# A four-layer graph network on one core: prep joined to the first node stage, softmax weights in PSUM, tables stored by node, and the ends of the last layers in parts

## The chip, the cores and the metric

One Trainium2 chip, one core of it. The metric is the device time of one execution in microseconds. The profiled execution is one of the kernel's own, so its trace is set against its own time. Engines: PE (TensorE), DVE (VectorE), ACT (ScalarE), POOL (GpSimd), SP (SyncE, which here only issues DMAs). A name with q (SPq, ACTq) is an engine's queue.

## The reference

3125 nodes with 128 numbers each, 50000 edges sorted by destination. Each layer works on h = relu(layernorm(x)); the last one on h of the layer before it.

```python
# layer 0, for each of 3 relations r
h = x @ W[r]; score = leaky_relu(a_s[src] + a_d[dst]); alpha = softmax over a node's edges of type r
out += softmax(rel_w)[r] * (segment_sum(alpha * h[src], dst) + bias[r])
# layer 1, for each of 5 ratings r
out += segment_sum(where(edge_type == r, (x @ W_r.T)[src], 0), tgt)          # out starts as x @ W0.T
# layer 2
out = relu((sqrt_d_inv * segment_sum(scaled[ts], hs)) @ weight.T)
# layer 3, two transformer convolutions
q, k, v = x @ Wq + bq, x @ Wk + bk, x @ Wv + bv
ea = exp(alpha - amax[dst]); a = ea / max(segment_sum(ea), 1e-16)[dst]
h = relu(segment_sum(a * v[src], dst) + x @ Ws + bs)                          # alpha = q[dst] . k[src] / sqrt(32)
return x + h                                                                # x after layer 2, h of the second convolution
```

## The kernel before, in words

Nodes lie in 25 tiles of 128 (NT), edges in slots of 128 that belong to one node tile each, eight slots to a group (G). A block (`nc.Block`) holds one program for each engine; a barrier of all engines stands between blocks. The order inside a block is written out by hand, with semaphores between engines. `Chain` (`do(...)`) makes an engine wait for its own last instruction. The blocks, in order, with what bounds them in time:

1. **prep** (L218 to L386). SP loads dst and builds `edge_tab`, ACT loads x. DVE works out where each tile's edges begin (the bounds, L314 to L354; through PE's matmul L274), and from them the indices for twelve gathers R0 (L264, POOL) of edge rows, and eleven R3 for the later layers. It computes bn_stats of x (L357), waits for R0, and makes the slots: index and code of each edge (L360 to L365), PE transposes them (L280), DVE copies them out (L372 to L375), and works out the offsets (L376 to L386) that `l0_edges` reads as registers. SP stores dl0.
2. **n0**, a `node_stage` (L426 to L523), used for n1, n2, t0n and t1n too. DVE finishes the norm (L408 to L419, with ACT's sqrt L493), ACT makes relu(norm(x)) (L424), PE transposes tiles in quads of four (L521), DVE copies each quad out of PSUM (L480), PE multiplies it by the weights (L514), and DVE and ACT copy products out (L535, L534; in layer 3 DVE adds the bias, L1814). SP stores runs of quads to a table in DRAM (`RUNS` = 0-3, 3-5, 5-7; L631): for layer 0 one store for each of 3 relations in rows of 132 floats (528 B), for layer 1 one for each of 5 ratings in rows of 512 B. The block ends when they have landed. In n0 POOL issues the gathers R3 (L390), and DVE then copies ND (L626).
3. **l0_edges** (L693 to L1264). POOL gathers the rows of the sources into a ring of 9 groups (L726; from the tenth group on it waits for PE's sums, `s_sum`). ACT makes one-hots (L770, L774, L783, L789), PE looks up the destination's scores (L849) and sums weighted rows (L866). DVE computes scores (`scores`, L1058 to L1062), multiplies rows by weights (`weigh`, L1069) and adds sums into the accumulator (`flush`, L1075). Five groups make a chunk, of which there are 12: at each chunk's end DVE finds the maxima (`scan`, L1086, and L1116 to L1128), ACT takes the exp (L801, L802) and copies the weights into the five groups' ring rows, beside the gathered 128 numbers (L806, `s_wc`), and DVE folds the sums of the weights (`rank_sums`, L1134 to L1141). Between, DVE sorts edges for later layers (L1165, L1166) in pieces.
4. **n1**, then **e1** (gather and sum of layer 1, POOL L1351), layer 2's scaled stage, **e2**, **n2**, **t0n**, **t0e** (transformer edges, `l3_edges` from L1550, POOL L1559), **t1n**, **t1e**, and a block `finish` (L1273) that stores x.
5. At the end of t0e and t1e `combine` (L1825 to L1837) divides `hid` by the sums and adds the skip part: denominators (L1829, L1830), two passes over 128 x 3200 (L1832, L1833), and a relu (L1835) or the relu added to x (L1837). t0n and t1n load their weights at their start (`prep_sp` of `l3_layer`).

`weigh` and the copies of the weights:

```python
for j in range(GC0):                          # ACT, at a chunk's end
    a.activation(ring_b[..][:, :, D:D + LW0], E_b[c % 2][:, j * G:(j + 1) * G, :], ACT.Copy).then_inc(s_wc, 1)
v.wait_ge(s_wc, m + 1)                        # DVE, weigh(m)
v.tensor_tensor(vq, vq, bc(rows[:, :, D:D + H].unsqueeze(3), [P, G, H, C]), ALU.mult).then_inc(s_wt, 1)
```

## Time and profile before

| | |
|---|---|
| three runs | 3296.59, 3305.16, 3306.45 us, median 3305.16 |
| profiled execution | 3294.66 us, its span 3292.8 us |
| granted clock of TensorE | 0.727 in the mean |
| busy | PE 1730.2 (53%), DVE 1978.4 (60%), ACT 1575.5 (48%), POOL 2081.3 us (63%) |
| prep and n0 | 0 to 112.2 us |
| l0_edges | 112.2 to 848 us |
| n1, e1 | 849.7 to 914.7, to 1451 us |
| layer 2's scaled stage, e2, n2 | to 1472, 2009, 2023.5 us |
| t0n, t0e | 2024 to 2065.7, to 2654 us |
| t1n, t1e | 2654.8 to 2691.1, to 3284 us |
| finish | 3284 to 3292.8 us |

The span is the time from the first to the last instruction of the profiled execution; 1.9 us of its time lie around it. Busy shares are means over stages with different bounds, so what a change is worth is read at the place of the change, in the timeline: each row there is one instruction or several like it, its start, its duration, and in brackets how long its engine stood idle before it and what ended that.

### The profile page before, as it was taken

The numbers are of one execution on the slowest core, as the hardware profiler recorded it, in microseconds if no ns is written. First come the engines' busy times: TensorE is split into PE (matmuls) and PEld (weight loads), VectorE is DVE, ScalarE is ACT, GpSimd is POOL, SyncE is SP. The second block draws the span as 40 slices with busy tenths as digits, with TensorE's granted clock in tenths as the row PEclk, the third lists the DMA queues.
The fourth block names the chain that finished last, engine by engine and source line by source line (L and its number), as shares of the span: only waits on it lengthen the run. The fifth ranks groups of instructions, "written<-read, shape, count | busy, mean of one in ns | idle before, by whom it ended". The sixth has DMA issues, their size and how long they took to land. (4 is left out here: it accounts for less than half of the span.)

```text
span 3292.8 us, 37389 instructions
## 1 busy us (share of the span) xinstructions
PE 1730.2 (53%) x9926; PEld 1430.6 (43%) x9926; DVE 1978.4 (60%) x5423; ACT 1575.5 (48%) x3077; POOL 2081.3 (63%) x2164
## 2 busy tenths in 40 slices
PE   1255665756556666643333335365565554556554
PEld 1244654645434444423333333354554433445443
DVE  5767678867677777741111114367667655766765
ACT  0144755743379888820000001376676515667663
POOL 3567777770067777747777771677777327777770
PEclk9656767767788888876565657687787776777776
DMA  3532333332232222211122113444454234444440
GB/s 90 105 82 67 85 79 76 83 74 72 76 85 53 53 53 53 53 50 53 52 53 53 53 52 40 142 134 129 128 138 127 57 93 130 130 127 137 128 127 28
DMA packets 176426, 279.98 MB, mean 85 GB/s; under 512 B 52488, under 2 KB 105985, under 8 KB 176231
## 3 DMA queue, kind: packets, MB, share of 16 engines
q0 software_dynamic: 82992, 199.20, 23.6%
q1 hardware_dynamic: 92400, 76.80, 8.7%
q8 instruction: 96, 1.57, 0.2%
q10 hardware_dynamic: 838, 1.60, 0.2%
q14 instruction: 100, 0.81, 0.1%
HBM read 253.05 MB, written 25.20 MB: 84 GB/s over the span
## 5 line engine op out<-in xcount | busy, mean ns | idle before, releaser
L1351 POOL DMA_INDIRECT A<-tab,A x832 | 789.4, 949 | 457.9 <-issue 253.0
L1559 POOL DMA_INDIRECT A<-tab,i x832 | 792.9, 953 | 428.1 <-issue 250.7
L1384 PE MATMUL ps<-A 128*128 128x128 f32 x1664 | 348.3, 394 | 515.8 <-DMA A<-tab,A 511.2
L726 POOL DMA_INDIRECT A<-tab,A x465 | 474.3, 1020 | 191.7 <-issue 140.8
L1384 PEld LDWEIGHTS ps<-A 128*128 128x128 f32 x1664 | 321.3, 296 | 551.8 <-issue 551.8
L1406 DVE TENSOR_SCALAR A<-iota_row,A 128x128 f32<-128x128 f32 x416 | 89.9, 306 | 432.0 <-PE ps L1384 419.2
L1648 PE MATMUL ps<-A 128*128 128x132 f32 x1664 | 267.6, 326 | 147.7 <-ACT A L1596 138.7
L1648 PEld LDWEIGHTS ps<-A 128*128 128x128 f32 x1664 | 246.8, 231 | 191.1 <-issue 190.7
L1630 PE MATMUL ps<-A 128*128 x1664 | 268.2, 328 | 54.3 <-ACT A L1579 52.8
L1630 PEld LDWEIGHTS ps<-A 128*128 128x128 f32 x1664 | 252.4, 240 | 65.4 <-issue 62.2
L493 ACT ACTIVATE SM<-SM 128x25 f32<-128x25 f32 x3 | 0.7, 225 | 566.7 <-DVEq L414 566.7
L1590 ACT ACTIVATE A<-iota,dlT 128x128 f16<-128x128 f16 x832 | 252.8, 386 | 0.0
L578 ACT ACTIVATE A<-A,ones 125x416 f16<-125x416 f16 x400 | 218.3, 628 | 46.8 <-PE ps L585 46.0
L1694 DVE TENSOR_TENSOR A<-A,ps 128x1024 f32<-128x1024 f32 x104 | 126.8, 1220 | 180.4 <-DMA A<-tab,i 152.2
L573 ACT ACTIVATE A<-A 125x416 f16<-125x416 f16 x400 | 218.3, 628 | 24.7 <-DMA A<-sort_dram 23.1
L1709 DVE TENSOR_TENSOR hid<-hid,ps 128x1152 f32 x104 | 140.5, 1351 | 105.2 <-PE ps L1648 105.2
L1406 DVE TENSOR_SCALAR A<-iota_row,dlT 128x128 f32<-128x128 f32 x416 | 126.7, 305 | 126.3 <-PE ps L1388 87.8
L866 PE MATMUL ps<-A 128*126 128x137 f32 x944 | 157.0, 332 | 29.2 <-DVE A L1069 27.6
L585 PE MATMUL ps<-A 125*128 125x416 f16 x800 | 168.7, 370 | 6.0 <-ACT A L578 6.0
L866 PEld LDWEIGHTS ps<-A 128*126 128x126 f32 x944 | 151.1, 235 | 40.6 <-issue 38.3
L1616 ACT ACTIVATE A<-A 40x512 f32<-40x512 f32 x22 | 13.8, 629 | 304.0 <-DVE SM L1751 304.0
L1575 ACT ACTIVATE A<-A,iota_p 128x1024 bf16<-128x1024 bf16 x104 | 117.8, 1133 | 84.6 <-DMA A<-dl_dram 84.6
(419 smaller groups left out, 3658.3 us busy)
## 6 DMA issues: line engine op xcount, KB each, us to landing
A<-dl_dram SPq DMA_DIRECT2D x104, 256.0 KB
A<-tab,A POOLq DMA_INDIRECT x1297, 2.5
hid<-dl_dram SPq DMA_DIRECT2D x59, 256.0 KB, 3.4
A<-tab,i POOLq DMA_INDIRECT x832, 2.8
tab<-A SPq DMA_DIRECT2D x5, 768.0 KB, 7.4
A<-tab SPq DMA_DIRECT2D x9, 384.0 KB, 6.3
tab<-A SPq DMA_DIRECT2D x2, 1536.0 KB, 5.9
tab<-A SPq DMA_DIRECT2D x5, 512.0 KB, 6.6
```

The source lines that it names most:

```text
L573: a.activation(mid[k][0:EP, :], iota_ns[0:EP, :], ACT.Abs, bias=phi[:, e:e + 1], scale=-1.0).then_inc(signal, 1)
L578: a.activation(buf[k][0:EP, LW:LN], mid[k][0:EP, :], ACT.Relu, bias=ones[0:EP, 0:1], scale=-1.0).then_inc(signal, 1)
L585: last = pe.matmul(out, t[0:EP, half_ * P:(half_ + 1) * P], t[0:EP, LW:LN], start=False, stop=False, skip_group_check=True)
L726: g.indirect_dma_start(out=ring_b[n % NR0][:, k, 0:WA0], out_offset=None, in_=tab0, in_offset=bass.IndirectOffsetOnAxis(ap=i0[:, s:s + 1], ...
L866: last = pe.matmul(flat[:, ds(offs[k], RWD)], oh_b[m % 2][:, k * Q0:(k + 1) * Q0], ring_b[m % NR0][:, k, :], start=False, stop=False, skip ...
L1351: g.indirect_dma_start(out=rows_b[n % 4][:, k, :], out_offset=None, in_=table, in_offset=bass.IndirectOffsetOnAxis(ap=idx[:, s:s + 1], axis=0)
L1384: last = pe.matmul(psf[:, ds(tiles[k], P)], oh_b[n % 2][:, k * P:(k + 1) * P], rows_b[n % 4][:, k, :], start=False, stop=False, skip_group ...
L1406: ins = v.tensor_scalar(oh_b[n % 2][:, k * P:(k + 1) * P], iota_row[:, :], loc[:, s:s + 1], None, ALU.is_equal)
L1559: g.indirect_dma_start(out=rows_b[n % NROW][:, k, :], out_offset=None, in_=tab3, in_offset=bass.IndirectOffsetOnAxis(ap=i3[:, s:s + 1], ax ...
L1590: ins = a.activation(gap_b[:, k * P:(k + 1) * P], iota16[:, :], ACT.Abs, bias=dlT[:, m * G + k:m * G + k + 1], scale=-1.0)
L1630: last = pe.matmul(LOOK[n % 2][:, k * P:(k + 1) * P], oht_b[n % 2][:, k * P:(k + 1) * P], QSf[:, ds(tiles[k] * 2, D)], start=True, stop=True)
L1648: last = pe.matmul(flat[:, ds(offs[k], VW)], oh_b[m % 2][:, k * P:(k + 1) * P], val_b[m % NVAL][:, k, :], start=False, stop=False, skip_gr ...
```

## The change

- **Prep and n0 are one block** (`start=True`). The functions of prep are called inside `node_stage`: on DVE `start_v` with bn_stats, the norm, the sums over W, `bounds_v`, the quads, then `slots_v`; on POOL R0's gathers and right behind them R3's; on PE the bounds' matmul between the second quad's transposes and the first products, and the slots' transposes at the end; on SP dst, the weights, `edge_tab`, the tables, dl0. `offsets_v`, the eleven operations on one partition, opens `l0_edges`.
- **Weights in PSUM.** ACT copies a chunk's weights for `weigh` into PSUM bank 6 (`EW`), once DVE has done the chunk's rank sums there (`s_scr`), and `weigh` reads them from there, waiting once a chunk (`s_ew`). The copies into the ring stay, for PE's sums, which wait for `s_wc` now.
- **Tables by node.** `tab0` has rows [node, relation] of 136 floats and `tab1` [node, rating] of 128, so that one store of 1632 B or 2560 B rows does for a run of quads. Indices become src * 3 + type and src * 5 + type. `RUNS` is 0-1, 1-3, 3-5, 5-7 in all node stages.
- **Layer 3.** The first convolution's weights are loaded in n2, the second's at the end of t0e. The first one's combine moves into t1n, by quads: two ahead, then quad q + 2 behind the copy of quad q, and the copy takes the relu along.
- **The end.** The last combine is done in four parts, and SP stores each part of x behind it, in t1e's block. `finish` is gone.

```diff
-        with nc.Block() as block: ...
+        def start_sp(sp): ...          # start_v, bounds_v, slots_v, offsets_v, start_pe, bounds_pe, slots_pe alike
...
-                do(v.scalar_tensor_tensor(I0f[0:RW0], t3f, float(NP), srcf, ALU.mult, ALU.add))
+            do(v.scalar_tensor_tensor(I0f[0:RW0], srcf, float(NREL), t3f, ALU.mult, ALU.add))
...
-        RUNS = ((0, 3), (3, 5), (5, 7))
+        RUNS = ((0, 1), (1, 3), (3, 5), (5, 7))
...
                 def _(v):
                     do = Chain(v, s_c)
+                    if start:
+                        start_v(v, do)
                     if norm:
-                        norm_stats_v(v, do, s_var, s_std, have=have)
-                    if not norm:
+                        norm_stats_v(v, do, s_var, s_std, have=start)
+                    if before_v:
+                        before_v(v, do, 0, s_h)
+                        before_v(v, do, 1, s_h)
+                    elif not norm:
                         v.nop().then_inc(s_h, len(QUADS))
                     if prep_v:
                         prep_v(v, do, s_wd, s_pw, s_pwc)
                     v.nop().then_inc(s_w, 1)
+                    if start:
+                        bounds_v(v, do)
                     for q, tiles in enumerate(QUADS):
                         v.wait_ge(s_ht, q + 1)
-                        v.tensor_copy(A3[:, 512 * q:512 * q + P * len(tiles)], ps[:, 4 + q % 3, 0:P * len(tiles)]).then_inc(s_htc, 1)
+                        to, got = A3[:, 512 * q:512 * q + P * len(tiles)], ps[:, 4 + q % 3, 0:P * len(tiles)]
+                        if before_v:
+                            v.tensor_scalar(to, got, 0.0, None, ALU.max).then_inc(s_htc, 1)
+                            if q + 2 < len(QUADS):
+                                before_v(v, do, q + 2, s_h)
+                        else:
+                            v.tensor_copy(to, got).then_inc(s_htc, 1)
                         if q:
                             evacuate(v, "v", q - 1)
                     evacuate(v, "v", len(QUADS) - 1)
+                    if start:
+                        slots_v(v, do)
...
         def l0_table_sp(sp, s_st, tiles):
-            for r in range(NREL):
-                store_rows(sp, s_st, tab0[r * NP:(r + 1) * NP, :], HN[:, :, r, :], tiles, WA0)
+            store_rows(sp, s_st, tab0.rearrange("(n r) w -> n (r w)", r=NREL), HNf, tiles, NC0)
...
                             a.wait_ge(s_e1, 2 * c + 2)
+                            a.wait_ge(s_scr, c + 1)
+                            a.activation(EW, E_b[c % 2][:, :, 0:H], ACT.Copy).then_inc(s_ew, 1)
                             for j in range(GC0):
...
                         pe.wait_ge(s_wt, m + 1)
+                        pe.wait_ge(s_wc, m + 1)
...
-                        v.wait_ge(s_wc, m + 1)
-                        v.tensor_tensor(vq, vq, bc(rows[:, :, D:D + H].unsqueeze(3), [P, G, H, C]), ALU.mult).then_inc(s_wt, 1)
+                        j = m % GC0
+                        if j == 0:
+                            v.wait_ge(s_ew, m // GC0 + 1)
+                        v.tensor_tensor(vq, vq, bc(EW[:, j * G:(j + 1) * G, :].unsqueeze(3), [P, G, H, C]), ALU.mult).then_inc(s_wt, 1)
...
                             weights(c)
                             rank_sums(c)
+                            v.nop().then_inc(s_scr, 1)
...
-            for r in range(NRAT):
-                store_rows(sp, s_st, tab1[r * NP:(r + 1) * NP, :], T1[:, :, r * D:(r + 1) * D], tiles, D)
+            store_rows(sp, s_st, tab1.rearrange("(n r) w -> n (r w)", r=NRAT), T1, tiles, NRAT * D)
...
+                    if l == 0:
+                        l3_weights_sp(sp, 1, s_w3)
+                    else:
+                        for k, (a, b) in enumerate(PARTS):
+                            sp.wait_ge(s_x, k + 1)
+                            c = min(b, FULL)
+                            sp.dma_start(out[a * P:c * P, :].rearrange("(t p) d -> p t d", p=P), x[:, a:c, :]).then_inc(s_out, 16)
+                        sp.dma_start(out[FULL * P:N, :], x[0:REST, FULL, :]).then_inc(s_out, 16)
...
-                    combine(v, do)
+                    if l == 1:
+                        denominators_v(v, do)
+                        for a, b in PARTS:
+                            do(messages_v(v, do, a, b))
+                            xs, hs = x[:, a:b, :], hid[:, a:b, :]
+                            v.scalar_tensor_tensor(xs, hs, 0.0, xs, ALU.max, ALU.add).then_inc(s_x, 1)
```

How the instructions stand in a row, at three places.

ACT at the kernel's start, after the change (x's two loads, the table load of the square root, the norm and relu):

```order
L238 DMA x<-in_x_dram 128x24x128
L240 DMA x<-in_x_dram 53x128 [waits s_pad]
L524 ACT_TABLE_LOAD [waits n0_var]
L524 ACTIVATE SM<-SM 128x25 [waits s_x]
L432 ACTIVATE hid<-x,SM 128x128 [waits n0_var]
L432 ACTIVATE hid<-x,SM 128x128 x11
```

Before, the load stood at the head of n0's block and waited for nothing; now it stands behind the wait for the variance.

ACT at the end of layer 0's first chunk, before:

```order
L801 ACTIVATE PR<-PR 120x4 [waits k0_x1]
L802 ACTIVATE A<-A 128x320
L806 ACTIVATE A<-A 128x8x8 [waits k0_e1]
L806 ACTIVATE A<-A 128x8x8 x4
L770 ACTIVATE hid<-hid,iota_p 128x1024 [waits k0_dl0]
```

and now:

```order
L838 ACTIVATE PR<-PR 120x4 [waits k0_x1]
L839 ACTIVATE A<-A 128x320
L842 ACTIVATE ps<-A 128x160 [waits k0_scr,k0_e1]
L845 ACTIVATE A<-A 128x8x8 x5
L807 ACTIVATE hid<-hid,iota_p 128x1024 [waits k0_dl0]
```

The copy into PSUM (L842) stands ahead of the ring copies and of the next one-hots, and waits for DVE's rank sums (`k0_scr`) as well as for the exp.

DVE at the end of t0e and the start of t1n, before (the combine, then t1n's quad copies L480 and evacuations L1814):

```order
L1829 TENSOR_SCALAR SM<-SM 128x100
L1830 RECIPROCAL SM<-SM 128x100
L1832 TENSOR_TENSOR hid<-hid,SM 128x3200
L1833 TENSOR_TENSOR hid<-hid,A 128x3200
L1835 TENSOR_SCALAR hid<-hid 128x3200
L1550 UNCONDITIONAL_BRANCH
L468 UNCONDITIONAL_BRANCH
L480 COPY A<-ps 128x512 x2
L1814 TENSOR_TENSOR A<-ps,A 128x2x256 x4
L480 COPY A<-ps 128x512
L1814 TENSOR_TENSOR A<-ps,A 128x2x256 x4
```

and now:

```order
L1583 TENSOR_SCALAR SM<-SM 128x100
L1584 RECIPROCAL SM<-SM 128x100
L1589 TENSOR_TENSOR hid<-hid,SM 128x512
L1590 TENSOR_TENSOR hid<-hid,A 128x512
L1589 TENSOR_TENSOR hid<-hid,SM 128x512
L1590 TENSOR_TENSOR hid<-hid,A 128x512
L503 TENSOR_SCALAR A<-ps 128x512
L1589 TENSOR_TENSOR hid<-hid,SM 128x512
L1590 TENSOR_TENSOR hid<-hid,A 128x512
L503 TENSOR_SCALAR A<-ps 128x512
L1589 TENSOR_TENSOR hid<-hid,SM 128x512
L1590 TENSOR_TENSOR hid<-hid,A 128x512
```

The whole passes are cut into quads, and the relu pass is gone into the copy L503; each quad's two small passes stand between copies.

## Rows read from the trace of the kernel before

**Rows 1.** Timeline, first two blocks (start us, us, engine line operation).
```profile
14.14 0.37 DVE L314 CAST A<-A 128x400 f32<-128x400 int32 x1 [6.33 <-DMA A<-in_dst_dram,A]
...
28.41 0.99 POOL L264 DMA_INDIRECT A<-edge_tab,A  x1 [19.53 <-DVE A L348]
...
31.41 4.93 DVE L357 BATCH_NORM_STATS2 SM<-x 128x6 f32<-128x128 f32 x25
...
42.55 0.98 POOL L264 DMA_INDIRECT A<-edge_tab,A  x1 [0.31 <-issue]
...
46.38 2.56 DVE L360 CAST A<-A 120x4608 f32<-120x4608 int32 x1 [10.04 <-DMA A<-edge_tab,A]
...
59.10 0.66 DVE L372 CAST A<-ps 128x480 int32<-128x480 f32 x1 [2.94 <-PE ps L280]
...
66.50 1.28 ACT L493 ACT_TABLE_LOAD   x1 [65.73 <-PEq L218]
...
72.96 0.56 DVE L616 TENSOR_TENSOR A<-A 128x384 f32<-128x384 f32 x1 [4.20 <-DMA SM<-in_L_gnn_rel_w_dram]
...
76.13 0.69 DVE L480 COPY A<-ps 128x512 f32<-128x512 f32 x1
...
112.21 0.96 DVE L939 CAST A<-A 120x1536 f32<-120x1536 int32 x1 [12.85 <-PEq L451]
```

**Rows 2.** Windows: us, busy per engine, PEclk, DMA share, GB/s; start, n1, t0n.
```profile
12.00:14.00 2.00, 0.00 (x0) 0.00 (x0) 0.00 (x0) 0.00 (x0) 0.00 (x0) 1.00 0.04 14
908.00:910.00 2.00, 0.00 (x0) 0.00 (x0) 0.00 (x0) 0.00 (x0) 0.00 (x0) 0.50 0.99 285
2063.00:2064.00 1.00, 0.00 (x0) 0.00 (x0) 0.00 (x0) 0.00 (x0) 0.00 (x0) 0.84 0.96 347
```

**Rows 3.** Waits of DVE, 240 to 746 us: total, times, longest.
```profile
DVE A L1058 <- DMA A<-tab,A: 18.5, 5, 7.4
```

**Rows 4.** Groups of POOL, 240 to 745 us: busy, mean ns, idle before.
```profile
L726 POOL DMA_INDIRECT A<-tab,A x383 | 382.1, 998 | 123.6 <-issue 116.4 <-PE ps L866 7.1
```

**Rows 5.** Timeline of layer 0: gathers, chunk border, weigh.
```profile
289.16 1.32 POOL L726 DMA_INDIRECT A<-tab,A  x1 [0.30 <-issue]
...
715.43 0.19 DVE L1058 COPY A<-ps 128x32 f32<-128x32 f32 x1 [7.44 <-DMA A<-tab,A]
...
733.90 0.84 ACT L806 ACTIVATE A<-A 128x64 f32<-128x64 f32 x5
...
736.91 1.25 DVE L1069 TENSOR_TENSOR A<-A 128x1024 f32<-128x1024 f32 x1 [1.45 <-issue]
...
739.41 1.97 POOL L726 DMA_INDIRECT A<-tab,A  x1 [0.30 <-issue]
```

**Rows 6.** Timeline of layer 3's first edge stage: PSUM operand and gather.
```profile
2189.81 1.22 DVE L1703 TENSOR_TENSOR A<-A,ps 128x1024 f32<-128x1024 f32 x1 [1.55 <-issue]
...
2190.56 0.95 POOL L1559 DMA_INDIRECT A<-tab,i  x1 [0.30 <-issue]
```

**Rows 7.** Timeline of n1's end.
```profile
901.98 9.08 SPq L631 DMA_DIRECT2D tab<-A  x6
```

**Rows 8.** Timeline from t0e's combine to t1n's end.
```profile
2643.67 0.21 DVE L1829 TENSOR_SCALAR SM<-SM 128x100 f32<-128x100 f32 x1
...
2651.78 1.83 DVE L1835 TENSOR_SCALAR hid<-hid 128x3200 f32<-128x3200 f32 x1
2661.04 0.69 DVE L480 COPY A<-ps 128x512 f32<-128x512 f32 x1 [7.43 <-DMA A<-in_L_gnn_bs_dram]
...
2665.96 0.69 DVE L1814 TENSOR_TENSOR A<-ps,A 128x512 f32<-128x512 f32 x1 [0.17 <-PE ps L514]
...
2687.43 0.36 SPq L631 DMA_DIRECT2D tab<-A  x1
```

**Rows 9.** Timeline of the kernel's end.
```profile
3280.09 3.49 DVE L1837 SCALAR_TENSOR_TENSOR x<-hid,x 128x3200 f32<-128x3200 f32 x1
...
3284.51 3.49 SPq L1277 DMA_DIRECT2D out_dram<-x  x1
```

More of the change, by code:

```diff
@@ new lines, in start_pe, with bounds_pe, slots_pe @@
+        def start_pe(pe):
+            pe.wait_ge(s_lc, 1)
+            pe.matmul(ps[:, 7, 0:EP], ones[0:EP, :], diagA[0:EP, 0:EP], start=True, stop=True).then_inc(s_ps, 1)
+        def bounds_pe(pe):
+            pe.wait_ge(s_lc, 2)
+            pe.matmul(ps[:, 3, 0:P], ones[:, :], diagA, start=True, stop=True).then_inc(s_ps, 1)
+        def slots_pe(pe):
+            pe.wait_ge(s_row, 1)
+            for q, Q in enumerate((I0f, CODE)):
+                for b in range(NB0):
+                    pe.transpose(ps[:, 4 + q, b * RB0:(b + 1) * RB0], Q[0:RB0, b, :], ident[0:RB0, 0:RB0])
+            for b in range(NB0):
+                last = pe.transpose(ps[0:1, 6, b * RB0:(b + 1) * RB0], tnc0[0:RB0, b:b + 1], ident[0:RB0, 0:RB0])
+            last.then_inc(s_tr, 1)
@@ L466, in _ @@
                             table_sp(sp, s_st, range(QUADS[q0][0], QUADS[q1 - 1][-1] + 1))
+                    if start:
+                        slots_sp(sp)
                 @block.vector
@@ L483, in _ @@
                     evacuate(v, "v", len(QUADS) - 1)
+                    if start:
+                        slots_v(v, do)
                     if after_v:
@@ L490, in _ @@
                 def _(a):
+                    if start:
+                        start_act(a)
                     if norm:
@@ L504, in _ @@
                 def _(pe):
+                    if start:
+                        start_pe(pe)
                     if prep_pe:
@@ L524, in _ @@
                             pe.wait_ge(s_w, 1)
+                        if start and q == 1:
+                            bounds_pe(pe)
                         if q:
@@ L529, in _ @@
                     products(len(QUADS) - 1)
+                    if start:
+                        slots_pe(pe)
         def copy_to(dst):
@@ L1266, in build @@
         node_stage("n0", [[(W0c.rearrange("p r w -> p (r w)"), NC0, "va"[t % 2], copy_to(HNf[:, t, :]))] for t in range(NT)],
[L1267 to L1268 removed]
+                   prep_v=l0_prep_v, prep_sp=l0_prep_sp, table_sp=l0_table_sp, after_v=l0_after_v, start=True)
         l0_edges()
[L1271 to L1278 removed]
         end_layer()
@@ L1544, in l3_edges @@
             s_dl = [sem(f"{tag}_dl{k}") for k in range(2)]
+            s_w3, s_x, s_out = (sem(f"{tag}_{n}") for n in ("w3", "x", "out"))
             def window(m):
```

407 lines of the change are left out of this document (196 added, 211 removed).

## The prediction

> **What bounds the kernel now.** I read the page first. POOL is the busiest engine, 2081 us of a span of 3292.8, and nearly all of it is the issuing of indirect gathers; but no engine is over 63%, so the averages settle nothing. I then read the timeline at the borders between blocks, where the busy engine changes, and in layer 0 the chain between POOL, DVE and ACT. The change leaves the edge stages of layers 1, 2 and both of layer 3 as they are (914.7 to 1451, 1472 to 2009, 2065.7 to 2654 and 2691 to 3284), so I count nothing there.
>
> - *Start, 0 to 112.2 us.* [rows 1] is the timeline of the first two blocks, in the order of time. One chain runs through them: the bounds of the edges on DVE (14.14 to 31.4), twelve gathers R0 (28.41 to 43.53), 10.04 us in which DVE waits for them, the slots, PE's transposes, the offsets to the barrier at 66; then the norm of the nodes from nothing, the products, and 12.85 us of waiting for the tables to be stored. The node stage needs x, and DMA traffic fell to 14 GB/s by 12 to 14 us [rows 2], so x lay in SBUF long before: the two blocks stand one after the other and need not.
> - *Layer 0, 112.2 to 848.3 us.* DVE waits for gathered rows (x L1058 on DMA) 18.5 us in five stretches, the longest and last of them ending at 715.43 [rows 3, 5]: up to there POOL bounds the stage in these stretches, after it DVE, ACT and PE do.
> - *POOL's own gathers.* 383 of them take 998 ns in the mean [rows 4], but 0.94 us undisturbed. Where one starts beside `weigh` (L1069, both operands in SBUF) it takes from 1.32 to 1.97 [rows 5]. Beside L1703 of layer 3, the same shape with one operand in PSUM, it stays at 0.95 [rows 6].
> - *Borders of layers 1 and 3, and the end.* [rows 7 to 9] show waits for stores, for weights, and for one output transfer issued after all work is done.
>
> **The change, part by part.**
>
> *A. Prep and node stage in one block.* The new chain on DVE, with the durations of [rows 1]: x down at 13.9 at the latest [rows 2], I take 15.0, since W's loads now go beside it; 25 bn_stats 4.93, to 19.9; the norm, which takes 2.2 us before (from 66.53 on), plus ACT's table load of 1.28, issued ahead of the wait before and behind it now by the order, to 23.4; the sums over W (L616 to L622), 72.96 to 75.98, 3.0 again, to 26.4; the bounds, 14.14 to 31.37, 17.2, to 43.6; the quads of copies and products, 76.13 to the end at 98.6, 22.4, to 66.0; the slots and PE's transposes, 46.38 to 59.10, 12.7, to 78.7; three copies of 0.66, and L626's 0.78, to 81.6; the barrier, 0.5. So l0_edges starts at 82.1 and not at 112.2: -30.1. Off the path: R0 can start at 26.4 + 13.2 (L314 to L348) = 39.7 and is down by 59 (twelve at 1.285, last landing 3.7), before the slots at 66.0; R3, eleven more, ends on POOL at 70 and lands at 73; the stores come from 55 on at the pace of before and end by 72 to 75, the store of dl0 at 77.5 or so. All lie under DVE's 78.7, and so does the 12.85 us wait for stores, most of which is gone. If this cover fails, R3's 14 us on POOL are late next, then the stores. The eleven offset operations (61.16 to 65.98, 4.9 us with their gaps) go to the head of l0_edges, where DVE works without a pause from 112.21 to 184.3, so they cost all of it: +4.9. **A: -25.** Ends: -31 if the table load hides and x is there at 13.9; -17 if PE and ACT stretch the quads by a third beside the bounds' small matmul, or the stores end last.
>
> *B. Weights in PSUM.* The removed contention: POOL's 382.1 us in 240 to 745 is 20.6 over 383 x 0.944 [rows 4]. I went through all gathers over 1.1 us in that window: 28 lie beside an L1069 and hold 13.3 us of it (289.16 the first, beside an L1069 from 288.44, and 739.41 the last, [rows 5]), 12 by 715.43; the rest lies beside scans and casts that stay. With L1703's 0.95 as the price [rows 6], -12. Against it: the copy into PSUM waits for DVE's rank sums of the chunk (the order rows above). ACT is done with the exp when its ring copies begin at 733.90, and the 1.45 us of idle time before L1069's 736.91 begin where the last rank sum ends, 735.46; 1.6 us of holding and 0.4 of copying [rows 5] put the next one-hots 2 us later in each chunk. Weigh itself started only at 736.91, behind a 1.45 us register load, so it does not wait. ACT has slack up to 715, so only the tail pays: +1.5 in the last chunk. The 136 floats of a gather for 132 cost nothing visible on POOL, which issues rows and doesn't move them: L1559, with rows twice as wide, takes 953 ns. **B: -10.5.** Ends: -16 (all the excess that ends before 715) and +3 (nothing gained, both delays paid).
>
> *C. Tables by node, one store for three or five.* In n0 the stores are under A. In n1 SP turns to the last run's stores at 901.98, when the last evacuation is done [rows 7], and the next block starts at 914.7 (table above): 12.8 us for issue and landing. The transfers run at 285 GB/s in 512 B rows at 908 to 910; at t0n's end, in rows of 1 KB, at 347 [rows 2]. SP's six issues from 901.98 take 9.08 us, 1.51 each [rows 7], so the last run's five are out only at 911.06. One store of five tiles is 1.6 MB: 901.9 + 1.6 to issue + 4.7 at 347 GB/s + 1.5 for what the run before left, the landing and the barrier = 909.7. **C: -5**, ends -2.5 (the transfer rate stays and a long row is issued slower) and -7. The fourth run (one quad alone) starts a store earlier and costs nothing on the path. The strided indices and the HB reload have the same number of instructions: 0, the reload hidden beside the last flushes.
>
> *D. Layer 3's weights early, layer 0's combine by quads.* Before: combine from 2643.67 to 2653.6, 7.43 us of waiting for the weights until 2661.04, and then PE-bound quads, four products 0.86 us apart and a transpose, 3.87 us a quad, until the last evacuation at 2687.4, where SP's last store begins [rows 8]. After: barrier, denominators 1.0, two quads of messages at 2 x 4/25 x 3.52 = 1.13 us each, first copy at about 2649; then a quad on DVE is 4 x 0.69 + 0.69 + 1.13 + gaps, 4.9 us, and DVE is the bound: 2649 + 6 x 4.9 + 0.7 = 2679. That is 8.4 us earlier than 2687.4: **D: -8.5**, ends -5 (PE and DVE take turns) and -10.5. In n2 and t0e the loads stand behind work on SP that nobody awaits: 0.
>
> *E. The output in four parts.* Before, SP issues at 3284.07 and 3284.51 (3.49 us) and the span ends at 3292.8 [rows 9], 9.2 us after DVE's end at 3283.58. After, the same DVE work in parts, +0.3; only three tiles and the rest remain to go, about 0.2 MB, with one issue of 0.4, one of 3.5 at most and a landing: ends at 3287.8. **E: -5**, ends -3 and -6.5.
>
> **Sum:** -25 - 10.5 - 5 - 8.5 - 5 = -54.0. The profiled execution took 3294.66 us, so 3240.7. The median of the three runs is 3305.16, the profiled one lies near the lowest (3296.59); 3305.16 - 54.0 = 3251. I put 3250, a step towards the lower level.
>
> By a rule of the notes the store part comes out otherwise. The Trainium skill, "DMA: Bandwidth & Descriptors", table of specifications, has 512 bytes as the smallest transfer at line rate; by it the 528 and 512 B rows are already wide enough and the wider ones win nothing on the wire. The row gives 285 against 347 GB/s; but these are different stages, and the reader may weigh it: the sum would be 2 to 5 us less.
>
> **Rivals.**
> 1. *The port relief doesn't reach the end* (B = 0, or +3). For it: DVE waits for rows only 18.5 us in all, and ACT is held in each chunk. Against: the waits at 663, 704 and 715 come last, and 12 us of excess lie ahead of them. Also the case in which the change doesn't do what it says: that L1069's length, not its ports, met long gathers. Sum -43.5 to -40.5: 3262 to 3265. Chance 0.16.
> 2. *The merged block is held*: the quads wait for ACT or POOL's R0 lands late because the bounds come at 26 and not at 14. A = -15: -44, 3261. For it: R0, R3, products and stores have never run together. Against: each has 5 to 10 us of cover in A. Chance 0.12.
> 3. *Row width gives nothing, only the issues do*: C = -2 and A less by 2: -49, 3256. This is what the rule of the skill's page would do. Chance 0.06.
> 4. *Slower: ACT becomes the bound of layer 0.* One mechanism: at each chunk ACT stands at the PSUM copy until DVE's rank sums are done, the one-hots of the next groups come late, PE sums late, POOL's ring is released late. It decides where a chunk loses what the other parts give: 43.5 / 12 = 3.6 us in each is no change, and from (43.5 + 10) / 12 = 4.5 us on it is slower, 3315 there. The row gives 2.0 us [rows 5], and ACT's 5.8 us a group against 10 us for which a group lasts leaves room (60 groups between 184 and 793 us). Chance 0.02; 0.03 for a middle, within 10 us of no change.
> The forecast has 0.61.
>
> **Numbers.** Range: likeliest case with the ends of A and B against the two levels of the runs (3297 and 3305): lowest 3297 - 65 = 3232, highest by rivals 1 or 2, up to 3265, and 2 more for the spread of the runs. I give 3233 to 3267, which leaves out the far end of each and rival 4 with its middle. About 0.3% or 10 us is what a measurement can tell from no change: faster 0.95, same 0.03, slower 0.02.
>
> **What would show it.** l0_edges' first DVE operation at 80 to 84 us, R0's last gather before 58, DVE's slots without a wait in front. Layer 0: gathers beside the new weigh at 0.95, mean of that window 0.965 or so, layer 0 some 6 us shorter (-10.5 + 4.9). A wait of DVE for ACT at the first weigh of a chunk would show the holding. n1's border 8 us for 12.8; t1n's last evacuation 35 us after t0e's last flush, not 44; output's last issue within 1 us of DVE's end. Wrong would be: gathers still at 1.3 beside weigh; the merged block longer than 90 us; a total above 3267 or below 3233.

## The result, and the profile after

The changed kernel takes 3246.91 us (median of four runs, 3244.22 to 3249.91) where the kernel before takes 3301.88 (four runs): ratio 0.984, 95% interval 0.9827 to 0.9853. The forecast was 3250, from 3233 to 3267. The profiled execution took 3244.22 us, its span 3242.4: 50.4 us less than before.

The page after, its span, its busy times and the row of layer 0's gathers:

```profile
span 3242.4 us, 37367 instructions
...
PE 1722.0 (53%) x9926; PEld 1419.0 (44%) x9926; DVE 1973.5 (61%) x5443; ACT 1578.2 (49%) x3089; POOL 2085.3 (64%) x2164
...
L763 POOL DMA_INDIRECT A<-tab,A x465 | 467.3, 1005 | 178.1 <-issue 139.9
```

Busy times hardly moved, as work was moved and not removed. So the 50.4 us are read from the borders between the stages. Each stage below runs from its first DVE or POOL operation to the next one's; t0e and t1e end with the last flush, and "end" is the rest of the span. Forecast is the term of the prediction.

| stage | before | after | change | forecast |
|---|---|---|---|---|
| start, to layer 0's first operation | 112.21 | 84.77 | -27.4 | -30.1 |
| layer 0, the offsets at its head | | 4.88 | +4.9 | +4.9 |
| layer 0, the rest | 737.57 | 735.07 | -2.5 | -10.5 |
| n1 | 65.56 | 58.59 | -7.0 | -5 |
| e1, layer 2 with n2, t0n, t0e's edges | 1728.29 | 1728.15 | -0.1 | 0 |
| t0e's last flush to t1e's first gather | 48.13 | 35.15 | -13.0 | -8.5 |
| t1e's edges | 580.18 | 579.37 | -0.8 | 0 |
| end | 20.86 | 16.42 | -4.4 | -5 |
| sum | | | -50.4 | -54.2 (A was rounded to -25) |

**Start.** The timeline of the merged block and layer 0's head, which answers to [rows 1]:

```profile
15.72 4.93 DVE L317 BATCH_NORM_STATS2 SM<-x 128x6 f32<-128x128 f32 x25 [7.74 <-DMA x<-in_x_dram]
...
22.16 1.28 ACT L524 ACT_TABLE_LOAD   x1 [21.40 <-DVEq L422]
...
23.71 0.32 DVE L424 RECIPROCAL SM<-SM 128x25 f32<-128x25 f32 x1 [1.69 <-ACT SM L524]
...
27.96 0.37 DVE L322 CAST A<-A 128x400 f32<-128x400 int32 x1
...
42.24 0.99 POOL L264 DMA_INDIRECT A<-edge_tab,SMI  x1 [33.19 <-DVE SMI L356]
...
45.99 5.81 PE L547 MATMUL ps<-A 128*128 128x408 f32 x8 [15.22 <-DVE A L507]
...
68.12 0.58 DVE L572 COPY A<-ps 128x408 f32<-128x408 f32 x1 [0.79 <-PE ps L547]
...
68.62 2.59 DVE L366 CAST A<-A 120x4608 f32<-120x4608 int32 x1
...
81.38 0.66 DVE L378 CAST A<-ps 128x480 int32<-128x480 f32 x1 [2.94 <-PE ps L284]
...
84.77 0.40 DVE L384 TENSOR_SCALAR A<-A 1x480 int32<-1x480 f32 x1 [0.55 <-PEq L459]
...
89.65 0.96 DVE L979 CAST A<-A 120x1536 f32<-120x1536 int32 x1
```

x holds DVE until 15.72 (forecast 15.0). The table load stands behind the variance, as the order showed, and the reciprocal comes at 23.71. The bounds begin at 27.96, R0's gathers at 42.24, and the slots at 68.62 have no wait in front: R0 is hidden, and the wait of 10.04 us is gone. PE's first eight products take 5.81 us, 0.73 each, where eight take 2.91 in the later quads; before, the first eight took 4.67. PE stands idle for 15.2 us in front of them now, but that the idling makes them slower is not shown: with the same 15.2 us in front they took 4.39 us in e1, and with 3.3 us in e8 5.57. The offsets lie from 84.77 to 89.62.

**Layer 0.** DVE's and ACT's waits in the ten middle chunks (215 to 725 us), against [rows 3]:

```profile
DVE A L1117 <- PE ps L906: 31.2, 22, 4.3
...
DVE A L1098 <- DMA A<-tab,A: 3.4, 1, 3.4
...
ACT PR L838 <- DVE A L1170: 182.5, 10, 26.4
...
ACT ps L842 <- DVEq L1276: 24.9, 10, 5.9
```

and POOL's group in 217 to 722, against [rows 4]:

```profile
L763 POOL DMA_INDIRECT A<-tab,A x385 | 376.0, 977 | 127.0 <-issue 116.2 <-PE ps L906 10.8
```

DVE's wait for rows fell from 18.5 to 3.4 us and a gather's mean from 998 to 977 ns. Counting the gathers over 1.1 us that run at the same time as a `weigh`, there are 7, and they hold 2.4 us more than 0.944 each; before there are 24 by this count, with 13.1 us (the prediction has 28 and 13.3). So POOL got its relief, though not all of it: others lengthened instead, and the excess of all gathers of the window over 0.944 fell from 20.5 to 12.6 us, by 8. And ACT stands 24.9 us at the PSUM copy, and flush's wait for PE's sums is 31.2 us where it was 15.5. In seven further profiles with the same code in layer 0 that wait is 20.8 to 33.3 us and the wait for rows 1.0 to 11.2, so the first is longer and the second shorter in all of them, by amounts that vary. One chunk border shows what the holding does and what it doesn't:

```profile
305.55 0.45 ACT L839 ACTIVATE A<-A 128x320 f32<-128x320 f32 x1
...
307.44 0.16 DVE L1183 TENSOR_TENSOR A<-A,PR 126x8 f32 x1
...
308.70 0.14 DVE L1234 TENSOR_SCALAR SM<-SM 25x1 f32<-25x1 f32 x1
...
309.00 0.31 ACT L842 ACTIVATE ps<-A 128x160 f32<-128x160 f32 x1 [3.00 <-DVEq L1276]
...
310.40 1.22 DVE L1111 TENSOR_TENSOR A<-A,ps 128x1024 f32<-128x1024 f32 x1 [1.56 <-issue]
...
313.27 3.86 PE L906 MATMUL ps<-A 128*126 128x137 f32 x16
...
317.26 1.44 DVE L1117 TENSOR_TENSOR A<-A,ps 126x1233 f32 x1 [2.76 <-PE ps L906]
...
317.40 0.94 POOL L763 DMA_INDIRECT A<-tab,A  x1 [2.25 <-PE ps L906]
```

ACT is done with the exp at 306.00. DVE ends the rank sums' last fold at 307.60, but a piece of the sort follows in this chunk (L1230 to L1234, in the same bank) before the bank is given free, so ACT's copy (L842) starts at 309.00 after 3.0 us. Flush then waits 2.76 us for PE (L1117), and POOL 2.25 us for a place in the ring (L763 at 317.40). But neither wait can be put down to the holding. The same border before, where ACT was not held (its exp ended at 328.25), and the same gather in e1, where nothing is copied into PSUM:

```profile
339.52 1.44 DVE L1075 TENSOR_TENSOR A<-A,ps 126x1233 f32 x1 [2.81 <-PE ps L866]
```

```profile
320.88 0.94 POOL L763 DMA_INDIRECT A<-tab,A  x1 [2.83 <-PE ps L903]
```

The first flush comes 11.3 us after the exp in both kernels: PE works without a pause from 308.78 to 317.13, at a granted clock of 0.50 (the lower of its two levels, 1.2 GHz), and is what flush waits for. The kernels part behind it, as the fifth flush after the exp comes 28.2 us later before and 31.6 now. The clock may have a part in that: it stayed at 0.50 until 324 us in this profile, and was 0.93 from 317 to 320 in e11, the same code, where the fifth flush comes after 29.4 us.

**The other borders.** Windows of n1's end, against [rows 2], and of t1n's first quads:

```profile
876.00:880.00 4.00, 0.29 (x3) 0.10 (x1) 0.51 (x2) 0.48 (x1) 0.00 (x0) 1.00 1.02 388
...
880.00:882.00 2.00, 0.00 (x0) 0.00 (x0) 0.00 (x0) 0.00 (x0) 0.00 (x0) 0.79 0.92 352
...
2616.00:2624.00 8.00, 7.69 (x23) 4.01 (x22) 7.89 (x14) 0.00 (x0) 0.00 (x0) 0.84 0.04 14
```

With 2560 B rows the stores move 388 GB/s (352 in the window in which they end), where 512 B rows moved 285; the last evacuation of n1 ends at 876.62 and SP goes on at 882.66, 6.0 us where it was 12.9. t1n, against [rows 8]:

```profile
2612.69 0.21 DVE L1583 TENSOR_SCALAR SM<-SM 128x100 f32<-128x100 f32 x1 [1.23 <-PEq L117]
...
2616.41 0.68 DVE L503 TENSOR_SCALAR A<-ps 128x512 f32<-128x512 f32 x1
...
2622.66 0.68 DVE L503 TENSOR_SCALAR A<-ps 128x512 f32<-128x512 f32 x1
...
2626.97 0.68 DVE L503 TENSOR_SCALAR A<-ps 128x512 f32<-128x512 f32 x1
...
2641.57 0.69 DVE L1879 TENSOR_TENSOR A<-ps,A 128x512 f32<-128x512 f32 x1 [0.17 <-PE ps L547]
```

The first copy comes 3.7 us after the denominators begin, a full quad takes 4.31 us (2622.66 to 2626.97), and the last evacuation ends at 2642.26, 30.8 us after the last flush's end at 2611.46; before it was 43.8. The end, against [rows 9]:

```profile
3238.42 0.56 DVE L1863 SCALAR_TENSOR_TENSOR x<-hid,x 128x384 f32<-128x384 f32 x1
...
3239.42 0.33 SPq L1632 DMA_DIRECT2D out_dram<-x  x1
```

The last transfer is issued at 3239.42, 0.4 us behind DVE's last part, and the span ends at 3242.4.

### The profile page after: what moved, and what is told of

Read it like the earlier page. It is cut to its first block and busy times, and to the rows that moved or that the text cites. A ratio compares the mean times of both kernels' runs of the same rounds, so it can differ in the third digit from the quotient of the medians.

```text
span 3242.4 us, 37367 instructions
## 1 busy us (share of the span) xinstructions
PE 1722.0 (53%) x9926; PEld 1419.0 (44%) x9926; DVE 1973.5 (61%) x5443; ACT 1578.2 (49%) x3089; POOL 2085.3 (64%) x2164
## 5 line engine op out<-in xcount | busy, mean ns | idle before, releaser
L763 POOL DMA_INDIRECT A<-tab,A x465 | 467.3, 1005 | 178.1 <-issue 139.9
L1417 PEld LDWEIGHTS ps<-A 128*128 128x128 f32 x1664 | 320.9, 296 | 553.4 <-issue 553.3
L1712 PE MATMUL ps<-A 128*128 128x132 f32 x1664 | 243.8, 306 | 162.6 <-ACT A L1660 153.7
L1712 PEld LDWEIGHTS ps<-A 128*128 128x128 f32 x1664 | 223.5, 212 | 204.9 <-issue 204.4
L1694 PEld LDWEIGHTS ps<-A 128*128 128x128 f32 x1664 | 247.7, 236 | 68.4 <-issue 64.3
L610 ACT ACTIVATE A<-A 125x416 f16<-125x416 f16 x400 | 218.3, 628 | 16.8 <-DMA A<-sort_dram 15.2
L906 PE MATMUL ps<-A 128*126 128x137 f32 x944 | 164.5, 342 | 33.9 <-issue 21.9
L906 PEld LDWEIGHTS ps<-A 128*126 128x126 f32 x944 | 159.4, 246 | 45.6 <-issue 42.9
L888 PE MATMUL ps<-A,hid 126*128 x944 | 147.5, 293 | 30.1 <-DVEq L1257 22.4
L888 PEld LDWEIGHTS ps<-A,hid 126*128 126x128 f32 x944 | 147.1, 245 | 33.7 <-issue 33.5
```

Of the source, the lines that this page charges most:

```text
L610: a.activation(mid[k][0:EP, :], iota_ns[0:EP, :], ACT.Abs, bias=phi[:, e:e + 1], scale=-1.0).then_inc(signal, 1)
L763: g.indirect_dma_start(out=ring_b[n % NR0][:, k, 0:WN0], out_offset=None, in_=tab0, in_offset=bass.IndirectOffsetOnAxis(ap=i0[:, s:s + 1], ...
L888: last = pe.matmul(LOOK[:, k, :], oht_b[n % 2][0:Q0, k * P:(k + 1) * P], nda[0:Q0, ds(tiles[k], LW0)], start=True, stop=True)
L906: last = pe.matmul(flat[:, ds(offs[k], RWD)], oh_b[m % 2][:, k * Q0:(k + 1) * Q0], ring_b[m % NR0][:, k, :], start=False, stop=False, skip ...
L1417: last = pe.matmul(psf[:, ds(tiles[k], P)], oh_b[n % 2][:, k * P:(k + 1) * P], rows_b[n % 4][:, k, :], start=False, stop=False, skip_group ...
L1694: last = pe.matmul(LOOK[n % 2][:, k * P:(k + 1) * P], oht_b[n % 2][:, k * P:(k + 1) * P], QSf[:, ds(tiles[k] * 2, D)], start=True, stop=True)
```

## The experiments

Each is the changed kernel with the edit shown. Stage lengths come from one profile each. In eight profiles whose code in layer 0 was the changed kernel's, that stage took 739.95 to 745.58 us, median 741.9, so a single one tells about 3 us. The third chunk alone took 49.9 us in six of them and 55.1 and 55.2 in two (e5 and e9), and what parts them is not known. e1, e2 and e3 ran four times each, e10 and e11 five times, the others once.

**e1, part B undone.**

```diff
-                            a.wait_ge(s_scr, c + 1)
-                            a.activation(EW, E_b[c % 2][:, :, 0:H], ACT.Copy).then_inc(s_ew, 1)
...
-                            v.wait_ge(s_ew, m // GC0 + 1)
-                        v.tensor_tensor(vq, vq, bc(EW[:, j * G:(j + 1) * G, :]...), ALU.mult)
+                        v.wait_ge(s_wc, m + 1)
+                        v.tensor_tensor(vq, vq, bc(rows[:, :, D:D + H]...), ALU.mult)
```

> The changed kernel with part B alone undone: no copy into PSUM, weigh reads the ring as before; the 136-float gathers and the tables by node stay. Layer 0 (first DVE operation of its block to the first bn_stats of n1) took 737.57 us before and 739.95 in the changed kernel, 4.88 of them the moved offsets. Theory H (the relief of POOL is real and ACT's holding at the PSUM copy ate most of it): layer 0 as before plus the offsets, 742.5 us, total +2.5 against the changed kernel. Rival W (the relief is worth the forecast 10 us, but the wider gathers or the tables by node cost some 8): layer 0 at 748 to 751.

Measured: layer 0 at 745.4 us; 3254.8 us in the median of four, ratio to before 0.9863 (0.9838 to 0.9887). DVE waits for rows again:

```profile
DVE A L1095 <- DMA A<-tab,A: 18.4, 7, 7.4
```

So B as a whole is worth 3.5 us by the stage against the median of the eight, and 745.4 lies inside their range. The whole runs don't settle it either: the ratios are 0.0023 apart, 7.6 us, with intervals that overlap, while e1's median is 50.1 us under that of the kernel before beside it, and the changed kernel's is 55.0 under, in e11 50.1. 745.4 lies between the 742.5 of theory H and W's 748; within the scatter it stands for H, and W isn't borne out.

**e2, the hold without the relief**: ACT waits and copies into PSUM, weigh reads the ring (of e1's diff the four lines of weigh alone).

> ACT still waits for the rank sums and copies into PSUM, but weigh reads the ring: the cost of B without its relief. Theory H: layer 0 at 748 to 752 us, 6 to 9 over the kernel with B undone, ACT's wait at the PSUM copy about 25 us in the middle chunks, DVE's waits for rows and for sums both long. Rival N (the relief is worth little, the holding costs nothing): layer 0 within 1 us of B undone, 742.5.

Measured: layer 0 at 752.8 us; 3259.7 us in the median of four, ratio 0.9867 (0.9845 to 0.989).

```profile
DVE A L1098 <- DMA A<-tab,A: 13.4, 4, 7.0
...
ACT ps L842 <- DVEq L1274: 24.6, 10, 5.9
```

ACT's wait is 24.6 us as in the changed kernel; the stage is 7.4 us over e1 and 10.9 over the median of the changed code. 22 gathers beside weigh hold 11.8 us of excess here. The relief is shown by this: 752.8 is 7 us over the longest of the eight, and only the operand of weigh differs, with the copy that it waits for. The holding is seen less surely. By these two profiles it costs 7.4 us, by the medians of four runs 4.9, and the runs of e1 and e2 overlap. Chunk by chunk against e1, the third and the fourth chunk lose 3.9 us each, and the others together nothing; the third is the one that also varies by 5 us between profiles of one code, and POOL's wait behind it (7.6 us at 326 us here) was 2.2 to 6.4 us in the eight. So N, with layer 0 within 1 us of e1, isn't borne out, but the 7 us are one profile against one.

**e3, the hold shortened**: ring copies ahead of the PSUM copy, and the bank given free at its last read.

```diff
-                            a.wait_ge(s_scr, c + 1)
-                            a.activation(EW, E_b[c % 2][:, :, 0:H], ACT.Copy).then_inc(s_ew, 1)
                             for j in range(GC0):
                                 ...
+                            a.wait_ge(s_scr, c + 1)
+                            a.activation(EW, E_b[c % 2][:, :, 0:H], ACT.Copy).then_inc(s_ew, 1)
...
                             do(v.tensor_scalar(FAC[0:Q0], ps[0:Q0, SCR, 480:480 + H], 1.0, None, ALU.add))
+                            if c not in (2, 3, 4):
+                                v.nop().then_inc(s_scr, 1)
```

> The ring copies go ahead of the PSUM copy on ACT, and DVE gives the bank free at its last read of it, not behind the rank sums. Theory H: ACT's wait at the PSUM copy falls from 24.9 us to under 8, DVE's wait in flush for PE's sums from 31 to about 20, layer 0 from 740.0 to 732 to 735 us. Rival N: layer 0 within 1 us of 740.

```profile
DVE A L1117 <- PE ps L906: 17.5, 18, 2.8
...
DVE A L1098 <- DMA A<-tab,A: 15.5, 7, 5.8
...
ACT ps L846 <- DVEq L1248: 4.4, 1, 4.4
```

The hold is mostly gone (three such rows, 7.6 us together) and flush's wait is 17.5 us, a little under the 20 expected. But layer 0 took 738.4 us, 3.5 under the median and not 7 to 10, and 3250.7 us in all, which the runs can't tell from the changed kernel. What came back is the wait for rows, 15.5 us. By the exp of the fifth chunk this kernel is 6.6 us ahead of the changed one, by the eleventh 0.4. POOL's chain is the floor now: 465 gathers of 1.00 us and 0.30 us of issue each, one behind the other, and DVE's last wait for rows ends 604 us after the block's start, as in the changed kernel (605). POOL itself waits for PE's sums only at its 73rd, 113th and 153rd gather, all in the first 240 us of the block, 25.3 us in all where the changed kernel had 25.9; so the shorter hold gave POOL's chain nearly nothing.

**e4_narrow and e4_pairs: row width or number of issues.** The first stores one relation or rating an issue into the same table, the second stores full rows in issues of two tiles.

```diff
-            store_rows(sp, s_st, tab1.rearrange("(n r) w -> n (r w)", r=NRAT), T1, tiles, NRAT * D)
+            for r in range(NRAT):                                    # e4_narrow (n0 alike)
+                sp.dma_start(tab1.rearrange("(t p r) w -> p t r w", p=P, r=NRAT)[:, a:b, r, :], T1[:, a:b, r * D:(r + 1) * D]).then_inc(s_st, 16)
+            for t in range(tiles[0], tiles[-1] + 1, 2):              # e4_pairs (n1 alone)
+                store_rows(sp, s_st, tab1.rearrange("(n r) w -> n (r w)", r=NRAT), T1, range(t, min(t + 2, tiles[-1] + 1)), NRAT * D)
```

> The tables keep their layout by node, but each run of quads is stored in 3 (n0) and 5 (n1) issues of one relation or rating each, in rows of 544 B and 512 B at a pitch of 1632 B and 2560 B. In the changed kernel n1's last evacuation ends at 876.62 us and the next block's first DMA is issued at 882.66, 6.0 us, where it took 12.9 before. Theory (row width and the number of issues give the gain): 12 to 14 us again, DMA at 280 to 290 GB/s, n1 6 to 8 us longer. Rival (the gain came from the fourth run, which starts a store earlier): 6 to 8 us, n1 within 1.5 us of the changed kernel's 58.6.

> Rows of 2560 B as in the changed kernel, but 13 issues of two tiles each in n1, where the changed kernel has 4 and the kernel before 15. Theory W (the width of the rows gives the gain): 6 to 7.5 us between last evacuation and next block, DMA over 340 GB/s. Theory I (the number of issues gives it): the last run's three issues cost 1.5 us each and more, 9 to 11 us, n1 at 62 us.

Windows 880 to 884 us, first e4_narrow, then e4_pairs:

```profile
880.00:884.00 4.00, 0.00 (x0) 0.00 (x0) 0.00 (x0) 0.00 (x0) 0.00 (x0) 0.79 0.98 286
```

```profile
880.00:884.00 4.00, 0.83 (x5) 0.41 (x3) 0.51 (x2) 0.60 (x1) 0.00 (x0) 1.00 1.02 389
```

n1 took 62.7 us with narrow rows (286 GB/s) and 59.1 with full rows in 13 issues (389 GB/s), the changed kernel 57.6 to 59.2. So it is the width of the rows, worth about 4 us; the number of issues costs nothing that shows. Narrow rows in four runs are still 2.9 us faster than before's three at the same rate (286 and 285 GB/s); an earlier first store is the likely reason, but the tables' layout differs too, so it is not shown. The start of layer 0 moved by 1 us at most (85.9 against 84.4 to 86.1): in n0 the width is hidden. The Trainium skill, "DMA: Bandwidth & Descriptors", table of specifications, gives 512 bytes as the least transfer at line rate; these stores disagree, 286 against 389 GB/s.

**e5, three runs** (`RUNS = ((0, 3), (3, 5), (5, 7))`).

> The changed kernel with the runs of quads as before: 0-3, 3-5, 5-7. Rows of 512 B at 285 GB/s took n1 to 62.7 us with four runs and (kernel before) to 65.6 with three, rows of 2560 B with four runs to 58.6. Theory (n1's stores are bound by the wire from the first store to the last, so an earlier first store is gained in full until the products are the bound): 8.2 MB at 385 GB/s are 21 us, the first store starts some 10 us later: n1 at 60 to 62 us. Rival (the last run alone sets the end): 58.6 within 0.5.

n1 took 57.7 us, where kernels with four such runs took 57.6 to 59.2. My theory was wrong, and the rival right but for its margin of 0.5 us: with full rows the fourth run brings nothing.

**e6 and e7, the halves of part D.** e6 loads the weights at the start of t0n and t1n, as before; e7 does the first combine whole at t0e's end, with its relu, and leaves the weights early.

```diff
-                    if l == 0:
-                        l3_weights_sp(sp, 1, s_w3)                   # e6; prep_sp and prep_v of before are back
...
+                    if l == 0:                                       # e7; before_v is gone
+                        denominators_v(v, do)
+                        do(messages_v(v, do, 0, NT))
+                        do(v.tensor_scalar(hid[:, :, :], hid[:, :, :], 0.0, None, ALU.max))
```

> Both convolutions' weights and biases are loaded at the start of t0n and t1n as before; the combine by quads stays. From the last flush of t0e to the first gather of t1e the changed kernel takes 35.2 us, the kernel before 48.1. Theory (the two halves of part D each hide what the other leaves): weights land 6 to 7.5 us after the block starts, the first products wait 2 to 3 us for them: 37 to 38.5 us. Rival (the early weights are the whole gain of D but the combine's length): 41 to 43 us. t0n within 0.5 us of 41.9.

> The weights come early, but layer 0's combine is done whole at t0e's end, as before. The wait of 7.4 us for the weights is gone, the combine's 10 us stand in front again, t1n is PE-bound at 3.9 us a quad: 48.1 - 7.4 + 1.1 = 41.8 us from the last flush to the first gather of t1e, against 35.2 in the changed kernel. If it is 40 or less, the quads of the changed kernel slow PE; if it is over 43, something else than the weights held the first copy.

From t0e's last flush to t1e's first gather: changed kernel 35.15 (35.2 in two and 36.7 to 37.1 in eight further profiles of the same code), e6 39.1, e7 43.8, before 48.1. What parts the three profiles from the eight is PE's first eight products in t1n, with the same code and 5.4 to 5.8 us of idling before the transposes: 4.1 us in the three, and 5.6 to 5.7 us in the eight, at a granted clock of 0.50 in the first 4 us. In e6 and e7 they took 5.66 and 5.67 us, so these two are set against the eight: the quads are worth about 7 us, and the early weights about 2, as e6's theory had it over its own base of 35.2. t0n took 41.9 us in e6 as in the changed kernel, so its weights' earlier loading gains nothing.

e7 took 2 us more than expected. A row and a window of e7, and the same of e11:

```profile
2626.70 0.69 DVE L507 COPY A<-ps 128x512 f32<-128x512 f32 x1 [2.44 <-PE ps L554]
...
2627.44 5.67 PE L547 MATMUL ps<-A 128*128 128x512 f32 x8
...
2625.00:2633.00 8.00, 7.46 (x17) 3.97 (x18) 3.46 (x5) 0.00 (x0) 0.00 (x0) 0.60 0.00 1
```

```profile
2620.59 5.69 PE L547 MATMUL ps<-A 128*128 128x512 f32 x8
...
2619.00:2627.00 8.00, 7.69 (x20) 3.73 (x20) 7.01 (x12) 0.00 (x0) 0.00 (x0) 0.64 0.00 1
```

The combine is followed by 2.44 us of waiting for the block's start and PE's transposes, of which the expectation had counted 1.1: before, they lay under the wait of 7.43 us for the weights. That is 1.3 us, and the way from the first copy to the first gather is 0.7 us longer than before. The clock doesn't explain it: PE idles for 12.9 us through e7's combine, and in e11 for 5.4, yet the first products are as slow in both (granted clock 0.60 and 0.64). The profiled changed kernel's 0.84 is that of the three fast ones.

**e8, offsets in the gaps and the table early.** The row of tiles is transposed at 41 us into bank 7, DVE copies it behind the second quad and does one operation behind each evacuation; ACT does a square root of a constant at the start.

```diff
+                        if e == "v" and extra:
+                            do(extra.pop(0)())
...
+            a.activation(SM[:, 420:421], ones[:, 0:1], ACT.Sqrt)
             a.wait_ge(s_x, 32)
```

> The offsets are computed in the quads' gaps of the merged block (their row is transposed while PE is idle at 42 us), and ACT loads the square root's table at the start. If DVE's gaps in the quads are free: the offsets leave layer 0's head (-4.9 us) and the copy of the row leaves the tail, the table load leaves the norm (-1.3), so layer 0's first operation other than the offsets (89.65 us in the changed kernel) comes at 82.5 to 84. If the gaps are PE's because DVE's evacuations release its banks: 87 to 88, the quads 4 us longer.

```profile
45.31 0.64 DVE L522 COPY A<-ps 1x480 f32<-1x480 f32 x1
...
46.62 0.58 DVE L593 COPY A<-ps 128x408 f32<-128x408 f32 x1 [0.67 <-PE ps L567]
...
47.12 0.39 DVE L392 TENSOR_SCALAR A<-A 1x480 int32<-1x480 f32 x1
...
49.41 0.58 DVE L593 COPY A<-ps 128x408 f32<-128x408 f32 x1 [1.91 <-PE ps L567]
```

Layer 0's first operation other than the offsets comes at 81.85 us, where it came at 89.65: 7.8 us earlier, and a little earlier than the 82.5 to 84 of the theory. The offsets lie in DVE's gaps, as the rows show (L392 behind the evacuation L593 of 46.62, and PE is the one waited for). The whole span is 1.9 us longer than the changed kernel's, by stages with the same code: layer 2 with n2, t0e's and t1e's edges took 6.3 us more here. This is why the gain is read from the stage.

**e9, bounds first** (`bounds_v` ahead of bn_stats and the norm, and the table early).

> In the merged block the bounds stand ahead of bn_stats and the norm, and ACT loads the square root's table at the start. DVE waited 7.7 us for x (until 15.7) and 1.7 us for the square root. With the bounds first it works from the gather's landing at 14.3 on. Theory: 1.4 us from the start and 1.3 from the table, the norm's 3 us stay covered by the sums over W: layer 0 starts at 81.5 to 83.0 instead of 84.8 (five runs of this start: 84.4 to 86.1). Rival (POOL's earlier gathers R0 and R3 collide with x or the quads, or ACT's norm now stands in front of the first transposes): 84 to 87.

The start took 81.4 us, 3.3 less than the profiled changed kernel. The theory holds.

**e10, all of e3, e8 and e9; e11, the changed kernel again, on the same chip.**

> Everything that may help in one kernel: bounds first, the table early, the offsets in the quads' gaps, the ring copies ahead of the PSUM copy and the bank given free early. If the parts add up: start at 79 to 80, layer 0 at 735 (no offsets) less 0 to 2 for the shorter holding, 6 to 9 us under the changed kernel in the same job. If POOL's chain in layer 0 is the floor, the shorter holding adds nothing: 6 us.

> The changed kernel itself, beside the one before on the same chip: ratio to the kernel before 0.982 to 0.986, layer 0 at 739 to 743 us as in the runs that left it alone.

e10: 3238.57 us (3235.36 to 3243.46, five runs), ratio 0.9818 (0.98 to 0.9837). e11: 3248.3 us (3244.43 to 3250.57, five), ratio 0.9841 (0.9824 to 0.9858). The two ranges of runs don't touch; the medians are 9.7 us apart. e10 is faster than both kernels of the case, and by a little more than the 6 to 9 us expected.

```profile
79.42 0.96 DVE L1001 CAST A<-A 120x1536 f32<-120x1536 int32 x1 [0.54 <-PEq L473]
...
DVE A L1120 <- DMA A<-tab,A: 8.1, 3, 7.1
```

The start is 79.42 us (e11 84.40), and layer 0 took 738.7 without offsets at its head, against 741.8 with them in e11. So the gain is the start's, 9.9 us to layer 0's first operation other than the offsets: without its offsets e11's layer 0 is 736.9 us, and e10's is 1.8 longer, not at the 733 to 735 expected. The shorter hold added nothing, and flush's wait, 17.5 us in e3, is 28.0 here. The last wait for rows is the 7 us one as in the kernel before: POOL's floor again, 602 us after the block's start.

## Why the prediction was right, and where its steps were off

The total, the side and the range were right, with a miss of 3 us. The terms were less good than their sum. In the profiles the change is worth 50.4 us and not 54.0, by the medians of the runs 55.0; A and B fell 10.6 us short, and C and D gave 6.5 of it back, which is luck.

- **A** was forecast at -25 and measured -22.6. The mechanism was as said: R0, R3 and the stores lie under DVE's work, so rival 2 is out, though layer 0's first operation came at 84.77 us, a little behind the 80 to 84 named. Short by 0.7 (x), 0.7 in the norm with its table load, 1.1 in the quads (the first eight products took 5.81 us, and 4.67 before) and small gaps. The slots and the offsets were right to 0.1 us.
- **B** was forecast at -10.5 and measured -2.5 in the profile. That profile is the shortest of the eight; by their median of 741.9, less the 4.9 of the offsets, it is -0.5 against the one profile of before, and -3.5 against e1, all within the scatter. So the sign that was named for it, a layer 0 some 6 us shorter with its offsets, didn't show: it was 2.4 us longer. Two terms were off.
  - The relief of 12 us was found at its place but smaller: 10.7 us beside weigh, and 8 in all gathers of the window. At DVE it shows as the end of the last wait for rows: 603.2 us after the block's start before, 611.4 in e1, and 605.4 in the median of the eight, 600.6 without the offsets. So 3 us of it arrived by before, and 6 by e1. Why e1 comes 3 us later than before with its offsets (608.1) is open.
  - "ACT has slack up to 715, so only the tail pays: +1.5". The tail is right: from the last wait for rows to the end of the stage it is 134.4 us before, 134.0 in e1, and 135.3 to 137.2 in the eight, some 2 us more. But I read the holding from one border, at 733 us, where no piece of the sort follows, as 1.6 us; the ten borders hold ACT 24.9 us, up to 5.9 at once, and the last wait for rows ends 5.7 us later in e2 than in e1. That is rival 4's mechanism at about a seventh of its breaking point, if it is more than scatter; the border at 306 us shows that a hold of 3.0 us need not move the next flush, and e3 and e10, with most of the hold gone, won 3.5 us and nothing. In size B came out as rival 1 (B = 0) had it, though the relief does reach DVE.
- **C** was forecast at -5 and measured -7.0. From the last evacuation on I counted 1.6 us for the issue, 4.7 at 347 GB/s and 1.5 for the rest, 7.8; it took 6.0. The issue took 0.36 us, under transfers that were still going on, which is the larger part; the rate of 388 GB/s is worth half a us. Rival 3 is out by e4. Whether the fourth run matters: not with full rows (e5).
- **D** was forecast at -8.5 and measured -13.0, or 11.3 by most later profiles. From the first copy to the last evacuation I counted six quads of 4.9 us and 0.7, 30.1; it took 25.9. A full quad takes 4.31 us, as DVE's passes over 512 columns start 0.61 to 0.72 us apart and not 0.69 and a gap; and the intervals between the copies at either end, which have fewer evacuations or no messages, took 1.9, 3.5 and 3.0 us, where I had charged full quads. The difference between 13.0 and 11.3 is the speed of PE's first products.
- **E** was forecast at -5 and measured -4.4: the parts cost DVE 1.4 us more than the whole combine, not 0.3, and the span ends 3.4 us behind DVE, not 3.9.
- Edges not touched: 0 forecast, -0.9 measured, within the scatter: t1e's edges alone took 573.9 to 581.1 us in the kernels that have them in common.

What would have shown the holding in time: the order of `rank_sums` and all twelve borders of the trace, not one. Not separated: how much of e1's 745.4 us is the wider gather, since no kernel with 132 floats ran on the new tables.

## What to carry to other kernels

When an engine is made to wait for a hand-over once a round, price the wait at every round, look what the giving engine still has in front of it, and then ask whether the engine behind was waiting for something else anyway. Relief of a bound engine shows up only until the next chain is the bound: in e3, shortening the hold moved the waiting from PE's sums back to POOL's rows. Before a few us of a stage are explained from one profile, look at the stage in other profiles of the same code: here layer 0 varied by 5.6 us and t1n's border by 1.9, as much as the parts that were to be told apart. The safest gains were at block borders: work that can start earlier, and passes cut into pieces so that the next engine starts on the first.

## What the runs showed that I had not expected

- Stores from SBUF in rows of 512 B at a pitch of 2560 B went at 286 GB/s, full rows of 2560 B at 389, whether in 4 or in 13 issues.
- A `weigh` whose weights come from PSUM, and whose rows are still in SBUF, met 7 long gathers in the window and not 24. The Trainium skill, "SBUF — State Buffer", section "SBUF: two separate sides", says that a DVE operation with two SBUF inputs shares a port pair with GpSimd work that reads SBUF; the trace agrees. It also says that the other side is blocked fully; here a long gather lost 0.26 to 1.03 us beside 1.22 us of weigh, and 28 of the 49 weighs before met no long gather.
- PE's first products in a block can take much longer than later ones, and by how much varies in one code. At the kernel's start eight took 5.81 us (4.39 in e1) against 2.91 later, while the column of the granted clock read 1.00. In t1n eight took 5.6 to 5.7 us in eight profiles and 4.1 in three, against 3.60 later, at granted clocks of 0.50 and 0.87 in their first 4 us.
